# A gated cross-attention and expert layer: GpSimd's order, routing on logits, ScalarE normalisation, and unread products on TensorE

**Profiler page.** The page is one execution under the profiler, slowest core; times in us unless marked ns, Lnnn a source line. Parts: engine busy times, 40 slices in busy tenths (PEclk is TensorE's granted clock), DMA queues, the critical chain, the costliest instruction groups (busy, mean ns, idle before and its releaser), DMA issues.

```text
span 463.7 us, 10378 instructions
## 1 busy us (share of the span) xinstructions
PE 368.3 (79%) x3458; PEld 322.9 (70%) x3458; DVE 271.8 (59%) x692; ACT 191.5 (41%) x348; POOL 177.6 (38%) x258
## 2 busy tenths in 40 slices
PE   0634886988788698810799999999999999999990
PEld 0524775877677577710599998999989998877770
DVE  1279876798997998772355555544444455543320
ACT  1355867685676575200333333333333333132210
POOL 7238325445484576375002223333322222241221
PEclk9965959586686669555599999999999999999996
DMA  5997980000021021134302222223333322231201
GB/s 175 317 376 251 364 283 11 13 13 13 12 84 47 0 72 60 46 118 165 94 26 47 47 47 47 47 49 52 56 55 62 49 36 36 36 59 26 24 13 23
DMA packets 31143, 38.84 MB, mean 84 GB/s; under 512 B 3435, under 2 KB 27960, under 8 KB 31096
## 3 DMA queue, kind: packets, MB, share of 16 engines
q1 hardware_dynamic: 22856, 28.38, 19.3%
q0 software_dynamic: 7248, 9.72, 11.7%
q10 hardware_dynamic: 992, 0.09, 0.2%
HBM read 25.28 MB, written 12.90 MB: 82 GB/s over the span
## 4 chain that ended last, share of the span: by engine, by line
PE 59%; DVE 17%; issue 8%; POOL 5%; DMA 4%; ACT 3%; SPq 1%; POOLq 0%; DVEq 0%; ACTq 0%
PE pS L873 24%; PE pP L892 22%; PE pO L732 4%; POOL W L513 3%; DVE mx L1107 2%; DMA prob<-in_v_b 2%; POOL token_rows L485 2%; DVE prob L1114 2%; PE pT L798 2%; DVE qT L1174 1%; ACT W L585 1%; DVE xn L1062 1%; PE pP L723 1%; PE pO L850 1%; PE pO L787 1%
## 5 line engine op out<-in xcount | busy, mean ns | idle before, releaser
L540 POOL DMA_INDIRECT out<-rows,blk_tok x39 | 60.9, 1563 | 179.6 <-ACT rows L661 150.7
L873 PE MATMUL pS<-probT,W 128*128 128x256 f16 (+1 forms) x1104 | 116.3, 261 | 0.0
L873 PEld LDWEIGHTS pS<-probT,W 128*128 x1104 | 98.7, 99 | 14.8 <-issue 0.7
L892 PE MATMUL pP<-W,hidS 128*128 x936 | 105.9, 273 | 3.4 <-issue 2.9
L892 PEld LDWEIGHTS pP<-W,hidS 128*128 128x128 f16 x936 | 90.8, 98 | 15.0 <-issue 4.3
L1266 DVE CAST hidS<-prob 128x512 f16<-128x512 f32 x78 | 33.6, 431 | 96.7 <-PE pP L892 78.6
L513 POOL TENSOR_TENSOR W<-W 128x256 f16<-128x256 f32 x80 | 54.4, 713 | 71.7 <-ACT W L639 71.6
L652 ACT ACTIVATE prob<-pS 128x512 f32<-128x512 f32 x78 | 46.7, 598 | 60.4 <-PE pS L873 60.4
L1268 DVE TENSOR_TENSOR hidS<-prob,hidS 128x512 f16<-128x512 f32 x78 | 54.0, 693 | 2.7
L661 ACT ACTIVATE rows<-pP,blk_w 128x256 f32<-128x256 f32 x39 | 16.8, 472 | 93.2 <-PE pP L892 93.2
L732 PE MATMUL pO<-vbd,probT 128*128 128x51 f32 (+1 forms) x320 | 50.6, 318 | 0.0
(11 more groups left out here) (170 smaller groups left out, 379.7 us busy)
## 6 DMA issues: line engine op xcount, KB each, us to landing
W<-in_w SPq DMA_DIRECT2D x16, 1024.0 KB, 5.9
rows<-token_rows SPq DMA_DIRECT2D x39, 132.5 KB, 2.5
X<-in_x SPq DMA_DIRECT2D x4, 512.0 KB, 10.7
out<-X SPq DMA_DIRECT2D x16, 128.0 KB, 1.7
token_rows<-W SPq DMA_DIRECT2D x8, 132.5 KB, 3.0
out<-rows,blk_tok POOLq DMA_INDIRECT x39, 3.9
token_rows<-rows,sloti POOLq DMA_INDIRECT x32, 2.6
prob<-in_wkT SPq DMA_DIRECT2D x1, 256.0 KB
```

The lines of the kernel that those rows point to most:

```text
L540: pool.indirect_dma_start(out=out[:, :], out_offset=bass.IndirectOffsetOnAxis(ap=blk_tok[:, n:n + 1], axis=0), in_=yb[:, i % 2, h, :], in_ ...
L873: mm = pe.matmul(hbank[s % NS][:, m * w:(m + 1) * w], We[:, at(e), k, ws, f * P:(f + 1) * P].rearrange("p o n -> p (o n)"), xT[:, xp, k, : ...
L892: mm = pe.matmul(ybank[i % 2][:, h * D:(h + 1) * D], hidS[:, s % NS, hp, m * w + h * P:m * w + (h + 1) * P], We[:, at(e), 2 + f // (KF // ...
```

**Timings so far.**

| what | us |
|---|---|
| median of 3 runs | 460.51 (458.44 to 462.16) |
| the profiled execution's own time | 465.59 |
| its span in the trace | 463.7 |
| TensorE matmul busy | 368.3 (79%) |
| VectorE busy | 271.8 (59%) |
| ScalarE busy | 191.5 (41%) |
| GpSimd busy | 177.6 (38%) |

**Task.**

```python
x = x + tanh(g_xattn) * cross_attention(layernorm(x), ctx, mask)   # q, k, v projections with bias
h = layernorm(x)
probs = softmax(h @ gate_w)                    # 8 experts
top_p, top_i = top_k(probs, 2)
comb = one_hot(top_i) * (top_p / sum(top_p))   # two weights per token
x = x + tanh(g_ffn) * sum_e comb[e] * (gelu(h @ w1[e]) @ w2[e])
```

**Patch.**

- On GpSimd, the inverse deviations of a step come ahead of the weight subtractions; the step in four in which GpSimd subtracts both blocks is u = 0 instead of u = 1; a group's scatters come one step earlier, two tiles in u = 2 and two in u = 3.
- The first normalisation moves from VectorE to ScalarE, one tile ahead, as x * rstd + shift; GpSimd makes shift in two more operations.
- Selection works on logits instead of probabilities: the two weights come from one exponential of the gap of the two best logits. It stands at the end of step u = 0, the shares at the end of u = 1, the slots at u = 2.
- TensorE makes eight products of 512 columns that nobody reads, between the last value product and the query products of steps 3 to 15.

```diff
-    POOL_LOW = (1,)
+    POOL_LOW = (0,)
+    KEEP = 8
@@ inverse_deviation (GpSimd)
+                pool.tensor_scalar(nmean1[:, q], mv1[:, q, 0], -1.0, None, ALU.mult).then_inc(nmean1_done, 1)
+                pool.wait_ge(rstd1_done, c + 1)
+                pool.wait_ge(nmean1_done, c + 1)
+                pool.tensor_tensor(shift1[:, q], nmean1[:, q], rstd1[:, q], ALU.mult).then_inc(shift1_done, 1)
@@ GpSimd's step
-                if grp is not None and u == 3:
-                    pool.wait_ge(xn2_ready, (grp + 1) * GT)
+                if grp is not None and u == 2:
+                    pool.wait_ge(xn2_ready, min(s - GT, NT))
...
                     scatter(0, grp)
                     scatter(1, grp)
-                    if grp == NT // GT - 1:
-                        scatter(2, grp)
-                        scatter(3, grp)
-                if u == 0 and s >= 3 * GT:
+                if grp is not None and u == 3:
                     pool.wait_ge(xn2_ready, min(s - GT, NT))
-                    scatter(2, s // GT - 3)
-                    scatter(3, s // GT - 3)
+                    scatter(2, grp)
+                    pool.wait_ge(xn2_ready, min(s - GT + 1, NT))
+                    scatter(3, grp)
+                if s == 1:
+                    for c in range(1, 4):
+                        inverse_deviation(c)
+                t, a = s - 3, (u + 1) % 2
+                if live(t):
+                    pool.wait_ge(mv2_done, t + 1)
...
+                    pool.tensor_tensor(rstd2[:, a, :], ve2[:, a, :], neghalf[:, 0:1], ALU.pow).then_inc(rstd2_done, 1)
                 if live(s):
                     pool.wait_ge(w_scaled, s + 1)
...
...
@@ ScalarE
+            def normalise(t):
+                act.wait_ge(shift1_done, 1 if t < NT // 4 else 4)
+                if some(t - 1):
+                    act.wait_ge(xnT_ps, t - 1)
+                act.activation(xn[:, t % 2, :], X[:, t, :], ACT.Identity, scale=rstd1[:, t:t + 1],
+                               bias=shift1[:, t:t + 1]).then_inc(xn_ready, 1)
+            normalise(0)
...
-                    act.wait_ge(route_done, grp * 26 + 2)
-                    act.activation(rt["exp"][:, :, :], rt["shift"][:, :, :], ACT.Exp).then_inc(exp_ready, 1)
+                    act.wait_ge(gap_ready, grp + 1)
+                    act.activation(rv["odds"][:, :], rv["gap"][:, :], ACT.Exp).then_inc(exp_ready, 1)
...
                                        bias=qb16[:, g:g + 1]).then_inc(q_hi, 1)
+                if live(s + 1):
+                    normalise(s + 1)
@@ TensorE
                     values(2).then_inc(o_ps, 1)
+                if live(tp) and live(s):
+                    for n in range(KEEP):
+                        pe.matmul(pP[:, 1, :], ident16[:, :], wqs[:, 0, :, :].rearrange("p k n -> p (k n)"), start=True, stop=True)
...
-                if grp is not None and u == 2:
+                if grp is not None and u == 1:
                     pe.wait_ge(pick_ready, grp + 1)
@@ VectorE
-            def shift_logits(g, t0):
...
...
-                done(dve.tensor_reduce(V["sum"][:, :], R["exp"][:, :, :], AX.X, ALU.add))
-                done(dve.reciprocal(V["rsum"][:, :], V["sum"][:, :]))
-                done(dve.tensor_tensor(R["p"][:, :, :], R["exp"][:, :, :], wide(V["rsum"][:, :]), ALU.mult))
-                done(dve.tensor_reduce(V["m1"][:, :], R["p"][:, :, :], AX.X, ALU.max))
+                done(dve.tensor_reduce(V["m1"][:, :], lg, AX.X, ALU.max))
...
+                dve.tensor_tensor(V["gap"][:, :], V["m2"][:, :], V["m1"][:, :], ALU.subtract).then_inc(gap_ready, 1)
...
+            def share_out(g, t0):
+                dve.wait_ge(exp_ready, g + 1)
+                done(dve.tensor_scalar(V["ws"][:, :], V["odds"][:, :], 1.0, None, ALU.add))
+                done(dve.reciprocal(V["rws"][:, :], V["ws"][:, :]))
...
-                if live(s) and u != 2:
-                    dve.wait_ge(rstd1_done, 1 if isinstance(s, int) and s < NT // 4 else 4)
-                    normalise(s, u % 2)
-                if grp is not None and u == 3:
-                    give_slots(grp, s - (2 * UNROLL + 3))
-                if grp is not None and u == 1:
-                    shift_logits(grp, s - (2 * UNROLL + 1))
+                if grp is not None and u == 2:
+                    give_slots(grp, grp * GT)
...
-                if live(s) and u == 1:
-                    normalise(s + 1, (u + 1) % 2)
...
+                if grp is not None and u == 0:
+                    select_experts(grp, grp * GT)
                 if grp is not None and u == 1:
-                    select_experts(grp, s - (2 * UNROLL + 1))
+                    share_out(grp, grp * GT)
```

More of the change, by code:

```diff
@@ L19 @@
 MASKED = -1.0e30
+TAKEN = -1.0e30
 UNROLL = 4
@@ L164, in flamingo_moe_block @@
         neghalf = sb("neghalf", [P, NT], F32)
+        nmean1 = sb("nmean1", [P, NT], F32)
+        shift1 = sb("shift1", [P, NT], F32)
         held = sb("held", [P, 1], F32)
@@ L174, in flamingo_moe_block @@
         rt = {n: sb("rt_" + n, [P, GT, E], F32) for n in
-              ("shift", "exp", "p", "eq", "c", "p2", "rank", "s1", "s2", "w1", "w2")}
+              ("eq", "c", "rest", "rank", "s1", "s2", "w1", "w2")}
         rv = {n: sb("rv_" + n, [P, GT], F32) for n in
-              ("max", "sum", "rsum", "m1", "f1", "m2", "f2", "ws", "rws")}
+              ("m1", "f1", "m2", "f2", "gap", "odds", "ws", "rws")}
         chosen = sb("chosen", [P, 2, NT, E], BF16)
@@ L247, in flamingo_moe_block @@
         rstd1_done = sem("rstd1_done")
+        nmean1_done = sem("nmean1_done")
+        shift1_done = sem("shift1_done")
         xn_ready = sem("xn_ready")
@@ L279, in flamingo_moe_block @@
         route_done = sem("route_done")
+        gap_ready = sem("gap_ready")
         exp_ready = sem("exp_ready")
@@ L300, in flamingo_moe_block @@
         share_done = sem("share_done")
+        first_share = sem("first_share")
         row_meta = sem("row_meta")
@@ L315, in attention_steps @@
             for s in range(NT + 2 * UNROLL):
-                step(s, s % UNROLL, s // UNROLL - 2 if s > 2 * UNROLL and s % UNROLL > 0 else None)
+                step(s, s % UNROLL, s // UNROLL - 2 if s >= 2 * UNROLL else None)
         def live(t):
@@ L527, in step @@
                     pool.tensor_tensor(rstd2[:, a, :], ve2[:, a, :], neghalf[:, 0:1], ALU.pow).then_inc(rstd2_done, 1)
+                if live(s):
+                    pool.wait_ge(w_scaled, s + 1)
+                    for c in (1, 0) if u in POOL_LOW else (1,):
+                        for n in range(0, F, PIECE):
+                            ins = pool.tensor_tensor(W[:, s * 2 + c, 1, n:n + PIECE], Wf[:, s * 2 + c + 2, n:n + PIECE],
+                                                     W[:, s * 2 + c, 0, n:n + PIECE], ALU.subtract)
+                        ins.then_inc(w_lo, 1)
             attention_steps(pool, step)
@@ L939, in _ @@
             dve.wait_ge(qb_done, 1)
-            SELECT = 20
+            SELECT = 11
+            SHARE = 14
+            ROUTE = 20
             def wide(v):
                 return v.rearrange("p (t o) -> p t o", o=1).broadcast_to([P, GT, E])
-            def shift_logits(g, t0):
[L948 to L952, removed]
             def select_experts(g, t0):
                 R, V = rt, rv
-                base = g * 26
-                n = 2
+                base = g * ROUTE
+                n = 0
                 def done(ins):
@@ L966, in after @@
                     dve.wait_ge(route_done, base + n)
+                lg = logit[:, at(t0, GT), :]
                 dsc = desc[:, :].rearrange("p (o e) -> p o e", o=1).broadcast_to([P, GT, E])
@@ L970, in select_experts @@
                 oh2 = chosen[:, 1, at(t0, GT), :]
-                dve.wait_ge(exp_ready, g + 1)
-                done(dve.tensor_reduce(V["sum"][:, :], R["exp"][:, :, :], AX.X, ALU.add))
+                dve.wait_ge(logit_sb, t0 + GT)
+                done(dve.tensor_reduce(V["m1"][:, :], lg, AX.X, ALU.max))
                 after()
-                done(dve.reciprocal(V["rsum"][:, :], V["sum"][:, :]))
-                after()
-                done(dve.tensor_tensor(R["p"][:, :, :], R["exp"][:, :, :], wide(V["rsum"][:, :]), ALU.mult))
-                after()
-                done(dve.tensor_reduce(V["m1"][:, :], R["p"][:, :, :], AX.X, ALU.max))
-                after()
-                done(dve.tensor_tensor(R["eq"][:, :, :], R["p"][:, :, :], wide(V["m1"][:, :]), ALU.is_equal))
+                done(dve.tensor_tensor(R["eq"][:, :, :], lg, wide(V["m1"][:, :]), ALU.is_equal))
                 after()
@@ L989, in select_experts @@
                 after()
-                done(dve.scalar_tensor_tensor(out=R["p2"][:, :, :], in0=oh1, scalar=-2.0, in1=R["p"][:, :, :],
+                done(dve.scalar_tensor_tensor(out=R["rest"][:, :, :], in0=oh1, scalar=TAKEN, in1=lg,
                                               op0=ALU.mult, op1=ALU.add))
                 after()
```

(37 more changed lines are left out.)

**Outcome.** Slower: a run takes 5.1% more time than it did.

The changed kernel takes 483.74 us (median of 4 runs, 482.5 to 487.31), against 461.07 us before: a ratio of 1.051, 95% interval 1.044 to 1.059. It is slower by some 23 us. Its profiled execution took 483.56 us, with a span of 481.8 us in the trace. The profiled execution of the kernel before took 465.59 us, 4.5 us above its median, so the two traces differ by only 18 us. A few executions fall into a slower state of the chip: all medians here are of all runs, the ratios leave those executions out, and where the two differ the ratios go first.

A forecast was written before the change was run, and what follows sets the result against it. The prediction took VectorE, TensorE at a reduced clock and a third engine to share the attention stage's bound. From 460.5 us it took 10 (VectorE), 4 (value products) and 2.5 (tail) and added 3: about 447 us, range 433 to 468.

The forecast's parts named there:

- The step that failed: Attention stage, TensorE: eight unread products a step, 22.6 us in all, lift the clock to 1.00; about 24.4 us needed, fits.
- The idle time that I counted on: Attention stage, TensorE: at clock 1.00 it needs about 24.4 us of a 30 us stretch, so the products fit.
- a gain of 1 us: Attention stage: shorter value products worth perhaps 4 us, against added queueing; the sum enters - 4 and + 3.
- The sum: Whole kernel: 460.5 - 10 - 4 + 3 - 2.5, about 447 us.
- VectorE's relief: Attention stage: 6 us from normalisations taken away, some 4 us from shorter selection; most of these 10 us credited.
- ScalarE's extra pass: Attention stage: ScalarE gains one pass per tile, within its slack; no cost in the sum.
- a small one in the tail: Tail: part of the 2 to 3 us saving given back because scatters now precede the last deviation; no separate size.
- The tail: Tail: scatters one step earlier and shorter selection save about 2 to 3 us, partly given back; - 2.5 in the sum.
- The opposite outcome: Attention stage: clock stays near 0.73, products cost 2.4 us a step, TensorE becomes the bound, about 470 us; slower 0.21.

**Why the prediction was wrong.**

The prediction was 447 us, between 433 and 468; measured were 483.7 us against 461.1 before. The main cause of the 23 us is the unread products. With them left out and all else as changed the kernel took 467.1 us instead of 483.7, so they cost 16.6 us; with GpSimd's order of before they cost 14.2 us (475.8 against 461.6). The second cause is GpSimd's deviations ahead of its subtractions: putting them back behind took the kernel from 483.7 to 475.8 us with the products, and from 467.1 to 461.6 us without. With both undone it stands where it stood before the change (a ratio of 1.000, 0.996 to 1.005). The products' price is not theirs alone: put into the kernel before, with nothing else changed, they cost only 1.2%, some 6 us. The 14 to 17 us need the rest of the change beside them. GpSimd's order accounts for 2 us of the difference; ScalarE's normalisation, which costs 4 to 7 us with the products in place, is the likeliest for more of it, but the difference was not taken apart further and stays open.

*The step that failed: that the products lift the clock to 1.00, so that TensorE needs about 24.4 us of a stretch of 30 and the added work fits.* It was wrong twice. The clock rose only from 0.70 to 0.80 in the stretch from 60 to 180 us, and of that the products account for 0.74 to 0.80 (with them left out and all else as changed it was 0.74). Eight of the thirteen rounds ran wholly or mostly at the lower level and took 3.2 to 3.6 us: 37.5 us of products, or 2.9 us a step, where the prediction put down 22.6, or 1.74 a step. The Trainium skill, page "TensorE: Matmul & The Clock Gate", section "Wait — 56ns, not 53.3ns?", gives a 512-column matmul 426.7 ns at the lower level (1.2 GHz) and 215.7 ns at the higher (2.4 GHz). The trace agrees: by these figures eight take 3.41 and 1.73 us, as an estimate, and the chain of waits has rounds of 3.41 and 1.73 us. And work does not fit because there is room in the sum of a stretch. TensorE's products run in program order, and these stood ahead of the query products that ScalarE was waiting for, behind value products that had only just been released. ScalarE's queue then carried the delay to the copy that the next step's value products need. The chain of waits shows the loop closing over one step, 12.2 us with 3.41 us of products. The idle time that I counted on lay elsewhere in the step, where TensorE waits for ScalarE's copy of the probabilities (10 us in all between 60 and 205 us).

*The products were put at a gain of 1 us, and they cost 14 to 17.* The sum had 3 us of cost, it seems for the added queueing, a figure that it took from no row, and 4 us back from cheaper value products. The value products got 1 to 2 us cheaper: 51.6 us in all with the products and 53.5 with them left out, or 45.7 and 46.7 with GpSimd's order of before. Sixteen products in place of eight cost a further 10 to 13 us, while their own time grew by 20.1 us and the value and query products gave 8.7 back: neither eight nor sixteen paid for themselves.

*VectorE's relief was put at 10 us, and nothing came of it.* The work did go: VectorE's busy time fell from 271.8 to 258.2 us, more than forecast. But without the products and with GpSimd's order of before, the kernel took 461.6 us, no less than before, although its tail was some 3 us shorter. VectorE's high share of the steady stretches was no proof that its work set the step. Which of the remaining ties took over there was not isolated.

*ScalarE's extra pass of one normalisation per tile was taken to lie within its slack.* With the products, the loop through ScalarE was the limit, and the pass lay in it: with the normalisation on VectorE again, all else as changed, the kernel took 4 to 7 us less, about the 4.9 us that the chain of waits has of it.

*GpSimd's order had no term in the sum, save a small one in the tail.* At the start it puts the deviations of twelve tiles, which wait for VectorE's statistics, ahead of the second step's weight part, and ScalarE stood still for 10.6 us, where it was 1.7 us with the order put back. By the starts of VectorE's maximum over the scores, which every tile has once, 7 of the some 8 us that the order costs are lost in the first four tiles. In the steady steps it ties the weight subtractions to the same step's value products and residual, which nothing did before; there it cost 1 to 2 us.

*The tail was right:* 2 to 3 us were forecast, and 2.7 us came, from the last maximum over the scores to the end. The third group's scatters moved ahead as forecast, from 15.7 to 9.1 us behind that maximum; what the shorter selection gave beside it was not measured.

*The opposite outcome was named with the right culprit and the wrong condition.* I had the products costing time only if the clock stayed near 0.73, at 2.4 us a step and 470 us in all. The mean clock rose, the products took 2.9 us a step, and the loop through TensorE and ScalarE became the bound.

**What to carry to other kernels.**

Work added to keep a clock up should stand where its engine waits anyway; no run here moved the products to such a place, so that it would then be free is not shown. Ask of the place, not of the busy share: what is next in that queue, who waits for it, and does that waiter feed the same engine one step later? If so, the step grows by the added time, less what the better clock gives back: here the kernel lost 10 to 13 us for 20.1 us more of products. And before work that had slack is put behind a result of the same step (here the weight subtractions behind the deviations), look at what it releases, and at the first steps above all: here the order of two independent jobs on a lightly loaded engine cost some 8 us, most of it in the first four tiles.

**What the runs showed of the hardware.**

More products went with a higher granted clock, but never a full one: in the stretch from 60 to 180 us it was 0.74 in the changed kernel without products, 0.80 with eight a step and 0.85 with sixteen (0.70 in the kernel before), though TensorE was busy 105.12 us of 120 with eight. In the expert stage, busy all through, it was 1.00.

A GpSimd operation on one number per partition took 0.23 us at the median before the change, and 0.86 us, at most 1.18 us, after it, where it mostly begins beside VectorE's weight pass. In the timeline of the changed kernel:

```profile
123.08 1.21 DVE L1186 SCALAR_TENSOR_TENSOR W<-W 128x1024 f16<-128x1024 f32 x1
...
123.20 1.17 POOL L528 TENSOR_SCALAR ve<-mv 128x1 f32<-128x1 f32 x1 [2.41 <-DVE mv L1178]
```

It begins 0.12 us after VectorE's pass and ends 0.08 us after it. Where it begins later in the pass it is shorter by as much (0.74 us at 136.74 us, for a pass that begins at 136.19), and in the one step of four in which VectorE makes no such pass it took 0.22 us (at 66.20, 110.70 and 157.76 us). The pass reads two operands from on-chip memory. The Trainium skill, page "SBUF — State Buffer", section "SBUF: two separate sides", describes a port pair that VectorE and GpSimd share as an exclusive lock for a whole instruction, and names a VectorE operation with two such inputs as one that takes it against a GpSimd operation that reads the same memory, as this one does; these rows agree.
